# An audio tower on one core: the third stage in another order, its input normalised on ScalarE, and products of TensorE whose results are not read

### What does this kernel compute?

```python
h = tok(x)                                    # attention inside segments of 256 rows, every second segment: 3072 rows of 256
h = h + attn(layernorm(h))                    # softmax(q @ k.T / 16) @ v over all 3072 rows, head width 16
h = h + ffn(layernorm(h))                     # 4-bit block-quantised gate, up and down projections, 704 wide
h = h + circuit(h)                            # cumprod(cos(.)), two layernorms, a small relu network of width 1024
h = h + experts(h)                            # 8 experts, top 4, and a shared one

def fp4_linear(x, w):                         # in ffn
    return einsum('bsk,nk->bsn', quant_dequant(x), quant_dequant(w))
```

### Which lines change?

The layer norm of the input of stage three gets its own kind (`x3`): its statistics are taken by VectorE inside `product(i, 1)` and `product(i, 2)`, and the normalising goes from VectorE to ScalarE, between `silu(3)` and `hidden(2)` of the step before. The scaling that ScalarE does for it (`input_span`) goes to behind `hidden(3)` of the step before. On TensorE `down(1)` goes ahead of `gate_up(3)`, and `hidden(2)` ahead of `w2(0)`. Each step of GpSimd waits on a semaphore of its own kind. `keep_busy` issues products whose results nothing reads: one behind each of the attention's first 24 maxima and four behind the last (66 rows, 512 columns, float32r), and eight and six in a step that has X and Z (128 rows, 512 columns, float32), ahead of the waits for `u_ready` and for `qc_ready`.

```diff
@@ -59,8 +59,8 @@
 SPARE = EXPERTS * TOK
 META = 16
 AHEAD = 4
-NORMS = ("x", "y1", "z1", "z2", "y2")
-ACT_NORMS = ("y1", "z2")
+NORMS = ("x", "x3", "y1", "z1", "z2", "y2")
+ACT_NORMS = ("x3", "y1", "z2")
 EPS = 1e-5
 W12 = KD * W12_COLS
 W3 = HK * D
@@ -581,29 +582,26 @@
                 if isinstance(i, int) and i == CHUNKS + 1 and kind == "z1":
                     scatter(range(7, 8))
 
-            def shifts_before(i, kind):
-
-                if kind == "y1":
-                    return 0 if isinstance(i, int) and i == 1 else 2 * i - 3
-                return 2 * CHUNKS - 1 if isinstance(i, int) and i == CHUNKS + 1 else 2 * i - 2
+            def scale_norm(kind, c):
+
+                nm = norms[kind]
+                pool.wait_ge(s["var_" + kind], c + 1)
+                ins = nc.gpsimd.tensor_tensor(nm["rstd"][:, :], nm["var_eps"][:, :], neg_half[:, :], ALU.pow)
+                if kind in ACT_NORMS:
+                    ins.then_inc(s["scale_" + kind], 1)
+                    pool.wait_ge(s["scale_" + kind], c + 1)
+                    ins = nc.gpsimd.tensor_tensor(shift[kind][:, :], neg_mean[kind][:, :], nm["rstd"][:, :], ALU.mult)
+                ins.then_inc(s["rstd_" + kind], 1)
 
             def step(i, X, Y, Z):
                 for kind, there, c in (("y1", Y, i - 1), ("z1", Z, i - 2), ("z2", Z, i - 2), ("y2", Y, i - 1),
-                                       ("x", x_follows(i, X), i + 1)):
+                                       ("x3", x_follows(i, X), i + 1)):
                     if not there:
                         continue
-                    nm = norms[kind]
-                    pool.wait_ge(s["var_" + kind], c + 1)
-                    ins = nc.gpsimd.tensor_tensor(nm["rstd"][:, :], nm["var_eps"][:, :], neg_half[:, :], ALU.pow)
-                    if kind in ACT_NORMS:
-                        ins.then_inc(s["pool_order"], 1)
-                        pool.wait_ge(s["pool_order"], shifts_before(i, kind) + 1)
-                        ins = nc.gpsimd.tensor_tensor(shift[kind][:, :], neg_mean[kind][:, :], nm["rstd"][:, :], ALU.mult)
-                    ins.then_inc(s["rstd_" + kind], 1)
+                    scale_norm(kind, c)
                     scatter_after(i, kind)
 
-            pool.wait_ge(s["var_x"], 1)
-            nc.gpsimd.tensor_tensor(nm["rstd"][:, :], nm["var_eps"][:, :], neg_half[:, :], ALU.pow).then_inc(s["rstd_x"], 1)
+            scale_norm("x3", 0)
             pipeline(pool, step)
             stage_end(pool, 3)
 
@@ -773,6 +771,13 @@
                             bias=shift[kind][:, t:t + 1], scale=norms[kind]["rstd"][:, t:t + 1])
                 return ins
 
+            def input_norm(c):
+
+                normalise("x3", xa, c).then_inc(s["xn_ready"], 1)
+
+            def input_span(c):
+                span(PER * c + 1, xe[:, :, :], xa[:, :, :])
+
             def step(i, X, Y, Z):
                 silu, hidden = ffn_steps(i)
                 cosine, relu = circuit_steps(i - 1)
@@ -780,7 +785,6 @@
                 if Y and not X:
                     gate_exponentials(0)
                 if X:
-                    span(PER * i + 1, xe[:, :, :], xa[:, :, :])
                     act.wait_ge(s["xqT_ps"], i + 1)
                     A(xqT[:, :, :], ps[:, 0:2, :], ACT.Copy).then_inc(s["xqT_ready"], 1)
                 if Y:
@@ -823,6 +827,10 @@
                     hidden(1)
                     tile_span(i, 2)
                     silu(3)
+                    if x_follows(i, X):
+                        if Z:
+                            act.wait_ge(s["gate_used"], z + 1)
+                        input_norm(i + 1)
                     hidden(2)
                     tile_span(i, 3)
                 if Y:
@@ -830,10 +838,14 @@
                     relu(5)
                 if X:
                     hidden(3)
+                if x_follows(i, X):
+                    input_span(i + 1)
                 if Y:
                     relu(6)
                     relu(7)
 
+            input_norm(0)
+            input_span(0)
             pipeline(act, step)
             stage_end(act, 3)
 
@@ -970,7 +982,7 @@
             od.settle()
             stage_end(dve, 1)
 
-            def quantise(dst, e, cc, nb, n):
+            def quantise(dst, e, cc, nb, n, meanwhile=None):
 
 
 
@@ -985,6 +997,8 @@
                 od.step(V.tensor_scalar(rec, am, (1.0 + 2.0 ** -22) / 6, 1e-12, ALU.mult, ALU.max))
                 od.step(V.reciprocal(am, rec))
                 V.tensor_tensor(v(dst), v(dst), wide(am), ALU.mult).then_inc(s["scaled"], 1)
+                if meanwhile is not None:
+                    meanwhile()
                 dve.wait_ge(s["span_ready"], n)
                 od.step(V.scalar_tensor_tensor(cc, e, FLOOR, dst, ALU.max, ALU.add))
                 od.step(V.scalar_tensor_tensor(cc, e, FLOOR, cc, ALU.max, ALU.subtract))
@@ -1078,7 +1092,7 @@
             flat = lambda t: t[:, :, :].rearrange("p a b -> p (a b)")
             tiles = lambda b: lambda t: b[:, t, :]
 
-            def product(c, t):
+            def product(c, t, meanwhile=None):
 
 
                 n = CT * c + t
@@ -1086,7 +1100,7 @@
                 dve.wait_ge(s["silu_ready"], n + 1)
                 V.tensor_tensor(f, g_t[:, :], psf[:, 1024 + FI:1024 + 2 * FI], ALU.mult).then_inc(s["gu_used"], 1)
                 dve.wait_ge(s["gu_used"], n + 2)
-                ins = quantise(f, flat(xe)[:, 0:FI], flat(xc)[:, 0:FI], FI // BLK, PER * c + t + 2)
+                ins = quantise(f, flat(xe)[:, 0:FI], flat(xc)[:, 0:FI], FI // BLK, PER * c + t + 2, meanwhile)
                 if t > 0:
                     ins = add_down(c, t - 1)
                 ins.then_inc(s["hq_ready"], 1)
@@ -1223,7 +1237,7 @@
                 if Y and not X:
                     gate_choice(0)
                 if X:
-                    od.step(normalise("x", tiles(xa), tiles(hx), "rstd_x", i + 1))
+                    dve.wait_ge(s["xn_ready"], i + 1)
                     ins = quantise(flat(xa), flat(xe), flat(xc), 64, PER * i + 1)
                     if not Y:
                         ins.then_inc(s["xq_ready"], 1)
@@ -1288,22 +1302,34 @@
                     od.step(V.tensor_copy(qc_pack[:, :, 32:32 + HD].bitcast(F32R), cs))
                     V.tensor_tensor(qc_pack[:, :, 64:64 + HD], cs, qc_pack[:, :, 0:HD], ALU.subtract).then_inc(s["qc_ready"], 1)
 
-                for t in range(1, CT):
-                    if t == 2 and x_follows(i, X):
-                        chunk_stats(i + 1)
-                    if X:
-                        product(i, t)
-
-            def chunk_stats(c):
-
-                norm_stats("x", tiles(h[:, bass.ds(c * CT, CT), :]), "var_x")
-
-            chunk_stats(0)
+                if X:
+                    ahead = x_follows(i, X)
+                    product(i, 1, (lambda: tile_stats(i + 1)) if ahead else None)
+                    product(i, 2, chunk_stats if ahead else None)
+                    product(i, 3)
+
+            def tile_stats(c):
+
+                for t in range(CT):
+                    ins = V.bn_stats(norms["x3"]["stats"][:, t, :], h[:, bass.ds(c * CT + t, 1), :].rearrange("p a d -> p (a d)"))
+                od.step(ins, s["waited"])
+
+            def chunk_stats():
+
+                nm = norms["x3"]
+                for t in range(CT):
+                    ins = V.bn_aggr(nm["mv"][:, t, :], nm["stats"][:, t, :])
+                od.step(ins)
+                V.tensor_scalar(neg_mean["x3"][:, :], nm["mv"][:, :, 0], -1.0, None, ALU.mult)
+                V.tensor_scalar(nm["var_eps"][:, :], nm["mv"][:, :, 1], EPS, None, ALU.add).then_inc(s["var_x3"], 1)
+
+            tile_stats(0)
+            chunk_stats()
             step(0, True, False, False)
             step(1, True, True, False)
             od.settle()
             with dve.Fori(2, CHUNKS - 1) as i:
-                od.enter(i - 2, 55)
+                od.enter(i - 2, 54)
                 step(i, True, True, True)
             od.leave(CHUNKS - 3)
             step(CHUNKS - 1, True, True, True)
@@ -1501,9 +1527,17 @@
                         ins = M(ps[VC * a:VC * (a + 1), 4, :], v1[:, kt, :], probs[:, j % 2, a, :], start=j == 0, stop=j == NJ - 1)
                     ins.then_inc(s["p_used"], 1)
 
+            def keep_busy(bank, st, mv, times):
+
+
+                for _ in range(times):
+                    M(ps[:, bank, :], st, mv, start=True, stop=True)
+
             pe.wait_ge(s["qst_ready"], 1)
             for n in range(3 * MAXG):
                 for_maxima(0, n)
+                keep_busy(4, q_st[0:KS, 0:P], kT[0:KS, 0:CW], 1)
+            keep_busy(4, q_st[0:KS, 0:P], kT[0:KS, 0:CW], 4)
             transpose_maxima(0)
             pe.wait_ge(s["qmax_ready"], 1)
             scores(0, 0)
@@ -1618,6 +1652,8 @@
                 if X:
                     pe.wait_ge(s["xqT_ready"], i + 1)
                     gate_up(0)
+                if X and Z:
```

(12 more changed lines are left out.)

### Where does the old version spend its time?

How to read it: one execution, slowest core, us unless ns; L and a number is a source line. 1 busy time by engine, 2 the same in 40 slices (tenths; PEclk the granted TensorE clock), 3 DMA queues, 4 the chain that set the end, 5 groups by cost and what they waited for, 6 DMA issues and landing times.

```text
span 1785.2 us, 21293 instructions
## 1 busy us (share of the span) xinstructions
PE 1559.3 (87%) x6854; PEld 1140.5 (64%) x6854; DVE 1239.5 (69%) x2347; ACT 620.9 (35%) x891; POOL 530.3 (30%) x498
## 2 busy tenths in 40 slices
PE   5779998768696877865799999999999999999998
PEld 4643443335463545554688888887888788887787
DVE  5554774677778787773566777777777777777776
ACT  2213546232323333231212333343343433434332
POOL 1001212000101011016573334454445544455432
PEclk8856998878797979877899999999999999999999
DMA  3310001000000000000201444455544554455544
GB/s 113 124 37 0 0 0 51 0 1 1 12 1 12 0 12 10 3 13 5 79 30 52 141 139 120 121 149 138 142 113 128 149 137 141 109 134 147 137 128 104
DMA packets 53231, 130.79 MB, mean 73 GB/s; under 512 B 18626, under 2 KB 36930, under 8 KB 48628
## 3 DMA queue, kind: packets, MB, share of 16 engines
q1 hardware_dynamic: 26308, 96.94, 14.8%
q0 software_dynamic: 26880, 33.31, 11.3%
HBM read 104.76 MB, written 28.08 MB: 74 GB/s over the span
## 4 chain that ended last, share of the span: by engine, by line
PE 53%; DVE 27%; issue 13%; ACT 4%; POOL 2%; DVEq 1%; POOLq 0%; ACTq 0%
PE ps L329 8%; PE ps L331 8%; PE ps L330 8%; DVE w_lo L1324 6%; PE ps L1579 5%; PE ps L1501 4%; PE ps L1541 4%; DVE prod_t L1357 4%; PE ps L1393 3%; PE ps L1465 3%; DVE w L1324 3%; PE ps L1556 3%; DVE hid_hi L1359 2%; PE ps L1451 2%; DVE u_lo L1370 2%
## 5 line engine op out<-in xcount | busy, mean ns | idle before, releaser
L329 PE MATMUL ps<-u_hi,w_hi 128*128 128x512 f32 (+1 forms) x814 | 328.2, 403 | 16.1 <-DVE w L1324 13.5
L639 POOL DMA_INDIRECT acc<-e_rows,scatter_ids x124 | 210.8, 1700 | 395.2 <-DVE e_rows L1344 366.8
L330 PE MATMUL ps<-u_lo,w_hi 128*128 128x512 f32 (+1 forms) x814 | 322.4, 396 | 0.0
L331 PE MATMUL ps<-u_hi,w_lo 128*128 128x512 f32 (+1 forms) x814 | 322.2, 396 | 0.0
L1722 PE MATMUL ps<-w,hid_hi 128*128 128x512 f32 x888 | 298.3, 392 | 0.0
L855 ACT ACTIVATE act_t<-ps 128x512 f32<-128x512 f32 x222 | 132.2, 595 | 372.7 <-PE ps L331 372.7
L1357 DVE TENSOR_TENSOR prod_t<-act_t,ps 128x512 f32<-128x512 f32 x222 | 152.0, 685 | 135.8 <-ACT act_t L855 134.7
L1724 PE MATMUL ps<-w,hid_lo 128*128 128x256 f32 x740 | 208.1, 281 | 0.0
L329 PEld LDWEIGHTS ps<-u_hi,w_hi 128*128 128x128 f32 x814 | 153.5, 189 | 64.1 <-issue 26.6
L1722 PEld LDWEIGHTS ps<-w,hid_hi 128*128 128x128 f32 x888 | 163.9, 187 | 36.1
L331 PEld LDWEIGHTS ps<-u_hi,w_lo 128*128 128x128 f32 x814 | 153.3, 188 | 36.8
(11 more groups left out here) (259 smaller groups left out, 2272.5 us busy)
## 6 DMA issues: line engine op xcount, KB each, us to landing
raw_w<-e_w SPq DMA_DIRECT2D x32, 1416.0 KB, 6.0
raw_w<-e_w SPq DMA_DIRECT2D x32, 768.0 KB, 7.5
xT<-x_cols SPq DMA_DIRECT2D x6, 512.0 KB, 5.6
h<-x_rows SPq DMA_DIRECT2D x6, 512.0 KB, 6.3
u_dram<-x SPq DMA_DIRECT2D x6, 512.0 KB, 2.6
acc<-h SPq DMA_DIRECT2D x6, 512.0 KB, 2.7
out<-acc SPq DMA_DIRECT2D x5, 512.0 KB, 7.5
x_rows_g<-u_dram,gather_ids POOLq DMA_INDIRECT x124, 2.8
```

Source lines behind the costliest of these rows:

```text
L329: nc.tensor.matmul(outp, st_hi, mv_hi, start=start, stop=False)
L330: nc.tensor.matmul(outp, st_hi, mv_lo, start=False, stop=False)
L331: return nc.tensor.matmul(outp, st_lo, mv_hi, start=False, stop=stop)
L639: nc.gpsimd.indirect_dma_start(acc, bass.IndirectOffsetOnAxis(ap=scatter_ids[:, n:n + 1], axis=0), e_rows[:, t, :], None, compute_op=ALU.a ...
```

### What were the times without the change?

| | |
|---|---|
| time, median of 3 (lowest to highest) | 1786.94 us (1783.3 to 1787.55) |
| profiled execution: its time, its span | 1787.48 us, 1785.2 us |
| TensorE busy, mean granted clock | 1559.3 us (87%), 0.915 |
| VectorE busy | 1239.5 us (69%) |
| ScalarE busy | 620.9 us (35%) |
| attention's first maxima, in the span | 105.4 to 120.7 us |
| first chunk of stage three: normalised by VectorE until | 310.3 us |
| a full step of stage three: end of `w2` to end of `w2` | 532.9 to 614.1 us |

### What was predicted before the run?

VectorE was taken to pace the first maxima, with TensorE at half clock; in third-stage chunks VectorE's chain bounds up to qc_ready, then TensorE. Sum: 1786.9 - 14 (maxima) - 8 (third-stage products) - 2 (normalising) + 5 (start) = 1768 us, range 1757 to 1788.

### Did it help?

| | before | after |
|---|---|---|
| time, median of 7 (lowest to highest) | 1787.37 us (1783.3 to 1789.18) | 1792.13 us (1791.01 to 1794.57) |
| profiled execution: its span | 1785.2 us | 1790.6 us |
| TensorE busy | 1559.3 us | 1605.8 us |
| VectorE busy | 1239.5 us | 1233.3 us |
| ScalarE busy | 620.9 us | 632.6 us |

What follows compares the result with a forecast made beforehand.

Steps and rivals of the forecast that it cites:

- The step that failed: Attention's first 24 maxima: gapless unread products lift TensorE's clock after some 5 us, about 2 us lost, net 14 us gained.
- The rival that the prediction named: Narrow 66-row products never lift the clock (6 us), six outlast their wait, start loses 5 us: 1804 us; slower had 0.09.
- The third stage's products: Unread products in the third stage's waits keep the clock up for gate_up(2): about 2 us in four chunks, 8 us.
- Normalising off VectorE: Third stage: moving normalisation off VectorE gains some 2 us in the first two chunks; elsewhere it lies in slack.
- The start of the stage: Third stage's first chunk: ScalarE normalises only behind its copies, where VectorE had it ready at 310.3: 5 us lost.
- The order: Third stage: the reordering gives and takes a 1 us wait, with no term in the sum.

### Why the prediction missed

The prediction was 1768 us, with a range of 1757 to 1788; measured were 1792.13 against 1787.37 before.

**The main cause: unread products with 66 of 128 rows filled did not lift TensorE's clock.** The step that failed said that a gapless stream between the attention's first 24 maxima would bring the clock to 2.4 GHz after some 5 us, lose 2 us there and give back 16 in the first chunk. In the changed kernel the stream ran from 105.5 to 127.8 us at a granted clock of 0.50, a pair took 0.85 us where VectorE alone needed 0.60, and the attention's first scores came 6.5 us later, with nothing in return. With these products taken out alone the kernel took 1785.04 us (0.9983 of before). With each of them replaced by one with 128 rows (float32, 256 columns, 0.85 us at half clock where the changed kernel's takes 0.43) the clock rose 5.7 us in and stayed, the stretch from the first scores to the attention's end took 154.9 us and not 174.1, and the kernel took 1772.5 us. With that kernel's unread products cut to 66 rows and nothing else changed, the clock stayed at 0.50 and it took 1804.13 us. With 128 rows the step's result came out as forecast, 14.1 us beside 14, made up of 4.7 us lost and 18.8 given back where 2 and 16 had been forecast.

The Trainium skill, in "TensorE: Matmul & The Clock Gate", Part 1, under "What's actually happening", says that "the default state is throttled, and activity releases the throttle." By that sentence alone the stream of the change should have released it. With 128 rows the trace agrees (0.50, then 1.00); with 66 rows it does not (0.50 for over 20 us), and the measurement decides.

**A sign that was passed over.** The trace of before showed it: from 120 to 165 us TensorE was busy for 42.98 of 45 us at 0.50. In each round of it five products had 66 rows, and four products had 128 rows but only 32 columns out; the clock rose only at 165 us, after three of the five (the maxima of the next chunk) had dropped out at 156 us. A stretch that is busy and stays cold contradicts the view that being busy is enough. The rival that the prediction named, narrow products that never lift the clock, at 6 us lost, is what happened (6.5 us), but it was held for the less likely case, and its 1804 us were too high because it was bundled with a third stage whose unread products cost 8 us, where they gained.

**The third stage's products, forecast at 2 us a step in four steps, 8 us:** right in mechanism. `gate_up(2)`, the product right behind the second filled wait, went from 6.84 to 4.99 us. With the third stage's unread products taken out alone the kernel took 1800.18 us, about 7 us more, and the four steps took 328.6 us where the changed kernel takes 319.4, so the products were worth 9.2 us there. The net gain beside the kernel before (325.6 us) is smaller, 6.2 us, as the rest of the change cost 3.1 us in these steps without them. In one of the four steps the six products left 1.30 us of their wait, the clock fell later, `down(1)` took 4.58 us, and the gain was 0.6 us and not about 2.

**Normalising off VectorE, forecast at 2 us in the first two steps and slack in the others:** 2.2 us less there (130.7 us for 132.9), but no run separates this from the new order, so the cause is not shown. **The start of the stage, forecast at 5 us lost:** 5.4 us. With ScalarE's first normalising put ahead of its weight copies the kernel took 1788.7 us, some 3.5 us less.

**The order, forecast to give and take a wait of 1 us:** in the changed kernel's trace the wait of 0.90 us only moves from `down(2)` to `down(1)`. Where the clock is not held up it costs more: with the third stage's unread products gone, the four steps took 3.1 us more than before the change, and `down(1)` took 4.68 us behind its wait, where it had taken 2.95.

With the terms as measured the sum is 6.5 (maxima) + 0.4 (rest of the attention) + 5.4 (start) - 2.2 - 6.2 (steps) + 1.3 (rest, not explained) = 5.2 us, 5.4 before rounding. With the failed term as forecast, 14 us gained and not 6.5 lost, it would have been some 1772 us.

### What carries over to other kernels?

Fill the array's rows in products that are to lift TensorE's clock: here 128 rows did it and 66 did not, with all else the same. Look in the trace for a stretch that is busy and still at half clock, and at the shapes that run in it, before paying for more of the same. A filler costs from its first instruction at the cold rate and gives only once the clock has risen, so size it at that rate against the engine that sets the pace. When work moves to another engine, look at what is queued ahead of it there the first time round, not only in the steady loop.

### What did the runs show of the hardware?

- 24 maxima with unread products of 66 rows between them stayed at 0.50 whether the unread ones were float32r with 512 columns (22 us) or float32 with 256 (34 us). With 128 rows in the unread ones alone, 1.00 came after 5.7 us, though every other product still had 66.
- Once at 1.00, the first chunk of the attention, with the same mixture of products that ran at 0.50 for some 35 us in the kernel before, stayed at 1.00 (130 to 165 us of that run). What raised the clock here and what kept it are not the same.
- Whether 128 rows of float32r would raise it too was not tried, nor any number of rows between 66 and 128, nor 128 rows with fewer columns out.
